# Graph-node features on one core: gathers of 128 rows, mended rows in a block of their own, results stored by block

## The diff under test

Three things are changed.

- *Mended rows.* `put_rows` and its steps are gone from GpSimd. `scanned_d[s]` is longer by 128 rows, behind the blank. At "mend" in PLAN ScalarE waits for `mend_done` and stores the tile `mended` there with a plain DMA. "heads" points the nodes that need a mended row at that block: it works out in which partition a node's run begins (`hp_n`) and ends (`tail_n`), and where they differ the address becomes the blank's, plus one, plus `tail_n`.
- *Gathers.* The tiles of node ends, addresses and gathered rows have 128 partitions in place of 125. The three more rows have end and count 0 and so point at the blank. Each of the 75 gathers has 128 rows; what reads them takes the first 125.
- *Stores.* The result is stored by SyncE in eight pieces, one for each block when it is ready.

The diff, cut (left out: the declarations of the other small tiles, which change likewise, and the reads that are narrowed to [0:NODE_P] in the same way):

```diff
-POOL_PLAN = [("scatter", 0, 2), ("scatter", 2, 4), ("mend", 0), ("scatter", 4, 5), ("put", 0),
-             ("scatter", 5, 7), ("scatter", 7, 9), ("mend", 1), ("scatter", 9, 10),
-             ("rest",), ("put", 1), ("fetch", 0, 0, 1), ("landed",), ("fetch", 0, 1, NODE_J), ("fetch", 1, 0, EARLY_J),
-             ("mend", 2), ("fetch", 1, EARLY_J, NODE_J - 2), ("put", 2), ("fetch", 1, NODE_J - 2, NODE_J),
-             ("fetch", 2, 0, NODE_J)]
+POOL_PLAN = [("scatter", 0, 2), ("scatter", 2, 4), ("mend", 0), ("scatter", 4, 7), ("scatter", 7, 9), ("mend", 1), ("scatter", 9, 10),
+             ("rest",), ("fetch", 0, 0, 1), ("landed",), ("fetch", 0, 1, NODE_J), ("fetch", 1, 0, EARLY_J),
+             ("mend", 2), ("fetch", 1, EARLY_J, NODE_J), ("fetch", 2, 0, NODE_J)]
...
-    scanned_d = [nc.dram_tensor(f"scanned_{s}", [P * M[s] + 1, FR], F32, kind="Internal").ap() for s in range(NP_)]
+    scanned_d = [nc.dram_tensor(f"scanned_{s}", [P * M[s] + 1 + P, FR], F32, kind="Internal").ap() for s in range(NP_)]
...
-        at_n = sb("at_n", [NODE_P, NP_, NODE_J], U32)
+        tail_n = sb("tail_n", [P, NODE_J])
+        over_n = sb("over_n", [P, NODE_J])
+        far_n = sb("far_n", [P, NODE_J])
+        at_n = sb("at_n", [P, NP_, NODE_J], U32)
...
-        got = sb("got", [NODE_P, NP_ - 1, NODE_J, FR])
-        feat = sb("feat", [NODE_P, NODE_J, 3 * FE])
+        got = sb("got", [P, NP_ - 1, NODE_J, FR])
+        feat = sb("feat", [P, NODE_J, 3 * FE])
...
-            cuts = [0, NB - 2, NB]
-            for k in range(2):
-                a, b = blocks[cuts[k]][0], blocks[cuts[k + 1] - 1][1]
-                sp.wait_ge(o_ready, cuts[k + 1])
+            for k, (a, b) in enumerate(blocks):
+                sp.wait_ge(o_ready, k + 1)
                 sp.dma_start(out.rearrange("(p j) f -> p j f", p=NODE_P)[:, a:b, :], o_s[:, a:b, :]).then_inc(out_done, 16)
-            sp.wait_ge(out_done, 32)
+            sp.wait_ge(out_done, 16 * NB)
...
-                    out=mended[:, s, :], out_offset=None, in_=scanned_d[s],
+                    out=mended[:, s, :], out_offset=None, in_=scanned_d[s][0:P * M[s], :],
                     in_offset=bass.IndirectOffsetOnAxis(ap=mend_at[:, s:s + 1], axis=0)).then_inc(mend_in, 16)
-
-            def put_rows(s):
-                pool.wait_ge(mend_done, s + 1)
-                pool.indirect_dma_start(
-                    out=scanned_d[s], out_offset=bass.IndirectOffsetOnAxis(ap=mend_at[:, s:s + 1], axis=0),
-                    in_=mended[:, s, :], in_offset=None).then_inc(mend_out, 16)
...
+                elif step[0] == "mend":
+                    s = step[1]
+                    act.wait_ge(mend_done, s + 1)
+                    act.dma_start(scanned_d[s][P * M[s] + 1:P * M[s] + 1 + P, :], mended[:, s, :]).then_inc(mend_out, 16)
...
+                v.memset(end_n[:, :, :], 0.0)
+                v.memset(cnt_n[:, :, :], 0.0)
...
                     st.inc(v.tensor_scalar(hp_n[:, :], beg_n[:, :], 1.0 / M[s], 0.5 / M[s] - 0.5, ALU.mult, ALU.add))
-
+                    st.inc(v.tensor_scalar(tail_n[:, :], end_n[:, s, :], 1.0 / M[s], -0.5 / M[s] - 0.5, ALU.mult, ALU.add))
+                    st.wait(dve)
+                    st.inc(v.tensor_scalar(hp_n[:, :], hp_n[:, :], ROUND, ROUND, ALU.add, ALU.subtract))
+                    st.inc(v.tensor_scalar(tail_n[:, :], tail_n[:, :], ROUND, ROUND, ALU.add, ALU.subtract))
+                    st.wait(dve)
+
+                    st.inc(v.tensor_tensor(over_n[:, :], tail_n[:, :], hp_n[:, :], ALU.is_gt))
+                    st.inc(v.scalar_tensor_tensor(far_n[:, :], tail_n[:, :], 1.0, at_f[:, :], ALU.add, ALU.subtract))
+                    st.wait(dve)
+                    st.inc(v.tensor_tensor(far_n[:, :], far_n[:, :], over_n[:, :], ALU.mult))
+                    st.wait(dve)
+                    st.inc(v.tensor_tensor(at_f[:, :], at_f[:, :], far_n[:, :], ALU.add))
+                    st.wait(dve)
                     st.inc(v.tensor_tensor(at_f[:, :], at_f[:, :], has_n[:, s, :], ALU.mult))
                     st.wait(dve)
-                    st.inc(v.tensor_scalar(hp_n[:, :], hp_n[:, :], ROUND, ROUND, ALU.add, ALU.subtract))
                     v.tensor_scalar(at_n[:, s, :], at_f[:, :], float(P * M[s]), None, ALU.add)
```

More of the change, by code:

```diff
@@ L175, in gnn_kernel @@
         rows = sb("rows", [P, GB, BT, FE])
[L177 to L183, removed]
-        at_n = sb("at_n", [NODE_P, NP_, NODE_J], U32)
+        end_n = sb("end_n", [P, NP_, NODE_J])
+        cnt_n = sb("cnt_n", [P, NP_, NODE_J])
+        has_n = sb("has_n", [P, NP_, NODE_J])
+        at_f = sb("at_f", [P, NODE_J])
+        beg_n = sb("beg_n", [P, NODE_J])
+        hp_n = sb("hp_n", [P, NODE_J])
+        hc_n = sb("hc_n", [P, NODE_J])
+        tail_n = sb("tail_n", [P, NODE_J])
+        over_n = sb("over_n", [P, NODE_J])
+        far_n = sb("far_n", [P, NODE_J])
+        at_n = sb("at_n", [P, NP_, NODE_J], U32)
         blank = sb("blank", [1, FR])
@@ L508, in _ @@
                     mend_rows(step[1])
-                elif step[0] == "put":
-                    put_rows(step[1])
                 elif step[0] == "fetch":
@@ L584, in _ @@
                     s = step[1]
+                    act.wait_ge(const_ready, 2)
                     act.wait_ge(table_out, 32 * (s + 1))
-                    act.dma_start(end_n[:, s, :], by_partition(ends_d[s][0:N_NODES])).then_inc(table_in, 16)
-                    act.dma_start(cnt_n[:, s, :], by_partition(counts_d[s][0:N_NODES])).then_inc(table_in, 16)
+                    act.dma_start(end_n[0:NODE_P, s, :], by_partition(ends_d[s][0:N_NODES])).then_inc(table_in, 16)
+                    act.dma_start(cnt_n[0:NODE_P, s, :], by_partition(counts_d[s][0:N_NODES])).then_inc(table_in, 16)
                 elif step[0] == "place":
@@ L1008, in _ @@
                     st.inc(v.tensor_scalar(at_f[:, :], end_n[:, s, :], -1.0 - P * M[s], None, ALU.add))
-                    st.inc(v.tensor_tensor(cnt_all[:, :], cnt_all[:, :], cnt_n[:, s, :], ALU.add))
+                    st.inc(v.tensor_tensor(cnt_all[:, :], cnt_all[:, :], cnt_n[0:NODE_P, s, :], ALU.add))
                     st.wait(dve)
                     st.inc(v.tensor_scalar(hp_n[:, :], beg_n[:, :], 1.0 / M[s], 0.5 / M[s] - 0.5, ALU.mult, ALU.add))
+                    st.inc(v.tensor_scalar(tail_n[:, :], end_n[:, s, :], 1.0 / M[s], -0.5 / M[s] - 0.5, ALU.mult, ALU.add))
[10 more added lines that the diff above has]
+                    st.wait(dve)
                     st.inc(v.tensor_tensor(at_f[:, :], at_f[:, :], has_n[:, s, :], ALU.mult))
                     st.wait(dve)
-                    st.inc(v.tensor_scalar(hp_n[:, :], hp_n[:, :], ROUND, ROUND, ALU.add, ALU.subtract))
                     v.tensor_scalar(at_n[:, s, :], at_f[:, :], float(P * M[s]), None, ALU.add)
-                    st.wait(dve)
                     st.inc(v.scalar_tensor_tensor(hc_n[:, :], hp_n[:, :], -float(M[s]), beg_n[:, :], ALU.mult, ALU.add))
@@ L1155, in _ @@
                     a, b = blocks[k]
-                    g = got[:, NP_ - 2, a:b, :]
+                    g = got[0:NODE_P, NP_ - 2, a:b, :]
                     dve.wait_ge(fetch_last[k], 16 * (b - a))
-                    st.inc(v.tensor_tensor(feat[:, a:b, 0:FE], feat[:, a:b, 0:FE], g[:, :, 0:FE], ALU.add))
-                    v.tensor_tensor(feat[:, a:b, FE:FR], feat[:, a:b, FE:FR], g[:, :, FE:FR], ALU.max)
+                    st.inc(v.tensor_tensor(feat[0:NODE_P, a:b, 0:FE], feat[0:NODE_P, a:b, 0:FE], g[:, :, 0:FE], ALU.add))
+                    v.tensor_tensor(feat[0:NODE_P, a:b, FE:FR], feat[0:NODE_P, a:b, FE:FR], g[:, :, FE:FR], ALU.max)
                     st.wait(dve)
-                    v.tensor_tensor(feat[:, a:b, FR:FR + FE], feat[:, a:b, 0:FE],
+                    v.tensor_tensor(feat[0:NODE_P, a:b, FR:FR + FE], feat[0:NODE_P, a:b, 0:FE],
                                     inv[:, a:b].unsqueeze(2).to_broadcast([NODE_P, b - a, FE]), ALU.mult).then_inc(feat_ready, 1)
```

12 lines of the change are left out of this document (6 added, 6 removed).

## The program it belongs to

```python
seg_sum = segment_sum(edge_attr, src, 3125)             # 3125 x 32
seg_max = segment_max(edge_attr, src, 3125)
cnt     = segment_sum(ones, src, 3125)
seg_mean = seg_sum / maximum(cnt, 1.0)
seg_max  = where(cnt > 0, seg_max, 0.0)
h = concatenate([seg_sum, seg_max, seg_mean, u[batch]], axis=1)   # batch is all 0
h = relu(h @ W1 + b1) @ W2 + b2                          # 97 -> 128 -> 64
out = layernorm(x + h)                                   # over the 64 features
```

## The kernel as it stood

| | us |
|---|---|
| median of three runs | 1207.63 |
| lowest, highest | 1206.93, 1208.21 |
| the profiled execution | 1209.06 |
| its span | 1207.0 |

### Profiler output for the unedited kernel

The page is one execution under the profiler, slowest core; times in us unless marked ns, Lnnn a source line. Parts: engine busy times, 40 slices in busy tenths (PEclk is TensorE's granted clock), DMA queues, the critical chain, the costliest instruction groups (busy, mean ns, idle before and its releaser), DMA issues.

```text
span 1207.0 us, 20217 instructions
## 1 busy us (share of the span) xinstructions
PE 584.1 (48%) x5866; PEld 504.5 (42%) x5869; DVE 756.5 (63%) x1935; ACT 390.3 (32%) x1891; POOL 899.8 (75%) x916
## 2 busy tenths in 40 slices
PE   6877466744457644444665754051614072000065
PEld 5766356634457634443653754041614071000023
DVE  8788599778877534337976743489793177019513
ACT  6666300623346533330151643041514060000012
POOL 4677777777777777777777777777777777777773
PEclk9986555555555555555565555555655555555576
DMA  2001101031230101101011010453231010044411
GB/s 87 13 13 34 34 13 35 15 122 50 85 123 13 35 14 34 35 13 36 14 35 35 13 35 13 180 231 124 92 153 40 14 39 13 13 150 166 147 22 36
DMA packets 37505, 71.49 MB, mean 59 GB/s; under 512 B 18523, under 2 KB 31881, under 8 KB 35670
## 3 DMA queue, kind: packets, MB, share of 16 engines
q1 hardware_dynamic: 5446, 28.50, 7.1%
q0 software_dynamic: 29584, 15.94, 5.7%
q10 hardware_dynamic: 2432, 26.57, 5.5%
HBM read 30.27 MB, written 40.59 MB: 59 GB/s over the span
## 4 chain that ended last, share of the span: by engine, by line
POOL 65%; issue 26%; DVE 5%; PE 2%; DMA 1%; POOLq 1%; ACT 0%; DVEq 0%
POOL sorted L439 61%; POOL got L485 3%; DVE rs L1078 2%; DVE rs L1080 2%; DVE hot_c L827 1%; PE misc_p L657 1%; DMA sorted<-rows,place 1%; PE match L806 0%; POOL mended L470 0%; DMA got<-scanned,at_n 0%; PE entry_p L796 0%; POOL scanned L476 0%; PE steps_p L796 0%; POOLq L454 0%; POOLq L451 0%
## 5 line engine op out<-in xcount | busy, mean ns | idle before, releaser
L439 POOL DMA_INDIRECT sorted<-rows,place x806 | 789.1, 979 | 257.1 <-issue 244.5
L538 ACT ACTIVATE rank_of<-match 128x128 bf16<-128x128 f32 x806 | 209.6, 291 | 390.5 <-PE match L686 242.3
L685 PE MATMUL match<-hot_t 128*128 128x128 bf16 x806 | 170.6, 300 | 112.2 <-ACT hot_t L527 112.1
L693 PE MATMUL entry_p<-part,hot_t 95*128 95x33 bf16 x806 | 112.9, 242 | 208.3 <-DVE part L865 208.3
L693 PEld LDWEIGHTS entry_p<-part,hot_t 95*128 95x128 bf16 x806 | 97.9, 124 | 217.9 <-DVE part L865 217.6
L538 ACT ACTIVATION_READ_ACCUMULATOR rank_of<-match 128x1 f32 x806 | 180.2, 224 | 0.0
L686 PE MATMUL match<-before,ident_b 128*128 128x128 bf16 x806 | 173.0, 303 | 0.0
L685 PEld LDWEIGHTS match<-hot_t 128*128 128x128 bf16 x806 | 111.5, 141 | 135.7 <-issue 129.0
L527 ACT COPY hot_t<-hot_tp 128x1024 bf16<-128x1024 bf16 (+1 forms) x101 | 102.0, 1010 | 44.6 <-PE hot_tp L674 43.9
L877 DVE TENSOR_TENSOR place<-base,rank 128x8 f32 (+2 forms) x101 | 17.1, 169 | 156.3 <-POOLq L446 129.1
L686 PEld LDWEIGHTS match<-before,ident_b 128*128 128x128 bf16 x806 | 114.4, 142 | 0.6 <-issue 0.3
(11 more groups left out here) (165 smaller groups left out, 878.5 us busy)
## 6 DMA issues: line engine op xcount, KB each, us to landing
sorted<-rows,place POOLq DMA_INDIRECT x806
scanned<-rs ACTq DMA_DIRECT2D x3, 4288.0 KB
rows<-in_edge_attr SPq DMA_DIRECT2D x20, 640.0 KB
xs<-sorted SPq DMA_DIRECT2D x3, 2144.0 KB, 9.3
scanned<-rs ACTq DMA_DIRECT2D x2, 2560.0 KB
scanned<-rs ACTq DMA_DIRECT2D x1, 4224.0 KB
scanned<-rs ACTq DMA_DIRECT2D x1, 3584.0 KB
xs<-sorted SPq DMA_DIRECT2D x2, 1280.0 KB, 9.3
```

Of the source, the lines that this page charges most:

```text
L439: pool.indirect_dma_start(out=sorted_d[s], out_offset=bass.IndirectOffsetOnAxis(ap=place[0:n, slot, t:t + 1], axis=0), in_=rows[0:n, slot, ...
L538: ins = nc.scalar.activation(rank_of[:, par, t, :], match[h][:, (t % (BT // 2)) * P:(t % (BT // 2) + 1) * P], ACT.Relu, accum_out=rank[:, ...
L685: nc.tensor.matmul(o, hot_t[:, par, t, :], hot_t[:, par, t, :], start=True, stop=False)
L693: nc.tensor.matmul(o, hot_t[0:HI, par, t, :], part1[0:HI, par, :, t], start=True, stop=False)
```

## Forecast, written ahead of the run

GpSimd's queue of indirect DMAs was taken to bound the kernel. 13.9 (block 7 earlier) − 1.4 (TensorE) + 5.0 (stores) = 17.5 us off the span of 1207.0: 1189.5, as a median 1190.1 us; range 1185 to 1197.

## On the chip

New time over old: 0.9842, so faster.

The changed kernel takes 1188.53 us (median of 4 runs, 1187.03 to 1190.31) against 1207.72 us (4 runs, 1206.93 to 1208.21): 0.9842 of the time, 95% interval 0.9825 to 0.9859, 19.2 us less. Forecast were 1190.1 us and the range 1185 to 1197. The span of the profiled execution fell from 1207.0 to 1186.1, by 20.9 us, where the sum had 17.5.

What follows compares the result with a forecast made beforehand.

Steps and rivals of the forecast that it cites:

- part 3: Gathers with 128 rows, 75 on GpSimd: 0.988 us each for 1.211, 1.29 us a step, 0.215 saved.
- part 1: Put-backs leave GpSimd: three steps of 1.29 us saved; ScalarE's replacing stores vanish in 35.6 us of cover.
- rival (e): Slower than before: ScalarE's wait for `mend_done` holds the placing of batches 94 to 100; at 60 us, 1214.5; chance 2%.
- part 2: More small VectorE products in the "heads" steps: cost 0, bare at most 4.5 us.
- The main reading: GpSimd reaches the last mend gather early, stands 6.8 us until the last chunk's store lands; mend gather at 1135.9.
- The landing of the last gather: Last gather, started at 1174.6, lands in 2.5 us, not 2.88; block 7 starts at 1177.1, 13.9 earlier.
- part 5: Output stores: five of eight move while gathers do; tail 3.0 us in place of 8.0, 5.0 gained.
- part 4: TensorE in the tail can't follow at the low clock: 9.3 us behind block 7's landing, before 8.0; 1.4 lost.
- rival (d): TensorE keeps the high clock in the tail: compute over at 1183.5, time 1187.1 us; chance 20%.
- (c): TensorE falls further behind, at the low clock from block 0 on: 1.5 to 2.5 us more, 1192; chance 15%.
- Rival (a): Tail stores go one after another: 6.7 us after compute, 3.7 later than forecast, 1193.8; chance 12%.
- The 1.4 of the prediction: TensorE's loss in the tail at the low clock, as entered in the sum: 13.9 − 1.4 + 5.0 = 17.5.

Runs made afterwards that it cites:

- Experiments 1 and 4: Kernel before with gathers of 128 rows alone: 1195.6 us; changed kernel with gathers of 64 to 127 rows, other nodes left out: 1230.04 and 1187.38 us.
- Experiment 5: Changed kernel with half of the last chunk's store left out: 1184.58 us.
- experiment 6: Changed kernel with the five late gathers put ahead of the last mend gather, into GpSimd's idle time: 1187.8 us, ratio 0.9834.
- experiment 3: Kernel before with eight output stores alone: 1202.54 us, ratio 0.9956.
- experiment 8: Changed kernel with late gathers ahead of the mend gather and split stores: 1185.11 us, ratio 0.9801; changed kernel again beside it: 1190.59 us, 0.9849.

## Afterwards

### Why the prediction was right, and where not

*The price of a gather (part 3).* Right in kind, 1.211 to 0.96 against a taken 0.988; a step is 1.261 us and not 1.29 (24 in 30.26), and 24 steps gave 0.7 us more than forecast. Experiments 1 and 4 show it. The prediction's 1.505 to 1.51 for a step of before is short of its own 36.63 us for 24, which are 1.526; it cost nothing, as the gain was counted from the row at 1188.10. The prediction could not choose between the bounds 0.979 and 1.211 but by one alike row; the lower bound itself was not low enough.

*The put-backs (part 1).* Three steps of 1.29 us left GpSimd. The last scatter starts 1.7 us earlier, 1.3 were forecast, and the scatters' own noise is larger than the difference. ScalarE's wait for `mend_done` held nothing: after it batch 94 is placed at 966.15 and scattered at 1000.83 in the changed kernel, so the cover is still 34.7 us, and rival (e) is out.

*VectorE's products (part 2).* Nothing, as forecast: VectorE still waits 53.26 us before the first scan, where it was 56.16.

*The new wait.* The main reading held: GpSimd now comes too early, stands 7.4 us (6.8 forecast), and the last chunk's store sets the mend gather at 1134.63 (forecast 1135.9). Of these 1.3 us 0.4 are the scatters', 0.9 the store's chain. Here went the rest of the gain: with 45 shorter gathers and two put-backs less GpSimd is free 13.8 us earlier (1127.2 for 1141.0), and only 6.7 of it reach the mend gather. Experiment 5 shows the cause, experiment 6 gets 2.7 of it back. The mended rows' store lands 3.0 us before it is needed (2.3 forecast).

*The landing of the last gather.* Taken as 2.5 us, the mend gather's; it was 3.36. The step that fails is in part 5, that the five early stores move "while gathers do" at no price. They hold gathers up by 0.9 us, as the runs with late or split stores (2.5 us) show; block 5's rows are as late (3.4 us). Beside gathers of 125 rows the same stores did not delay block 7 (2.85 us, experiment 3), and why is open.

*TensorE in the tail (part 4).* This step failed, in sign: 1.4 us of loss at the low clock were forecast, 1.7 us of gain came, 6.3 us in place of 9.3. The rows of one execution were read as the kernel's; yet compute took 9.5 us in the next execution. Over the eleven executions of the table it lies between 5.5 and 9.5, and goes with the granted clock (experiment 8). So the forecast (9.3) and rival (d) (1183.5 less 1177.1, 6.4) are no rivals but two draws of one kernel, 3 us apart; (c), 1.5 to 2.5 us above the forecast, came in none of the eleven. Whether the pause before block 5 decides it stays open: it precedes either level.

*The stores (part 5).* 8.0 to 3.4 us, 3.0 forecast. Rival (a), stores one after another, would have had 6.7. The rule of the Trainium skill that this rival cites (its "same page" is "DMA: Bandwidth & Descriptors", section "Rules for kernel authors": collect small transfers into a large one, as under 64 KB they are mostly overhead) would give a tail of 5.4 us as an estimate, by a fixed cost of 2.0 us that stands there for DMAs of GpSimd, while these are SyncE's. Here it does not agree. Three stores that each need 2.0 us end 3.4 us behind the last product, so they overlap, and most bytes are gone before. Split stores show where many small ones may bite: at the issue on SyncE.

The sum: 20.9 of span against 17.5 forecast, by steps +1.6 for the last gather (0.4 scatters, 0.9 the store's chain, 0.7 shorter steps, less 0.4 for two longer DMAs at the mend), −0.9 landing, +3.0 TensorE, −0.4 tail. The 1.4 of the prediction is 1.3 by its own figures (9.3 less 8.0). That the median lies within 1.6 us of the forecast is in part luck. The misses have both signs, and the largest, 3.0 us, is a level of the clock that a next execution need not get: the second traced execution did not, and its span was 1189.6 us, beside the 1189.5 of the sum.

### What to carry to other kernels

Look at the row count of every indirect DMA, and of every plain one on the path, for its divisors up to 16 and for the rows that one share then has: filling 125 rows to 128 with rows nobody reads, or cutting 125 into 112 and 13, adds few bytes or none and changes the price. Before forecasting a tail by TensorE's clock, read more than one execution. When an issuing queue gets faster, look for the transfer that it will now reach too early, and reorder what is behind that wait. A result that trickles out while it is computed shortens the tail by its bytes, but runs into the loads still under way.

### What the runs showed of the hardware

- An indirect DMA's time on GpSimd goes from 0.91 us (64, 96 rows) over 0.98 (120), 1.00 (100) and 1.20 (125) to 2.54 (127), with 0.30 us between two. The packets show 16, 15, 10, 5 and 1 shares; an estimate of 0.875 us and 0.013 for each row of a share fits all within 0.05.
- 806 scatters differ by up to 4 us in sum between executions, spread over the whole phase, and hide what is changed there.
- A store of 125 rows goes in five shares, at 103 GB/s in a stretch of 1 us; as 112 and 13 rows it reached 257.
- Eight stores in place of two shortened the tail from 8.0 to 2.9 us; beside gathers of 128 rows they delayed the last landing from 2.5 to 3.4.
- The same program got TensorE's tail at 2.4 GHz in one execution and at 1.2 GHz in another, 3.1 us apart.
